# Two GELU experts weighted by tanh of half their logits' distance, expert matmuls ahead of the router's, and a new order of every queue

## The chip, the cores and the metric

The kernel runs on all 8 cores of one Trainium2 chip, each core with 8 of the 64 samples and the same program. The time is the device time of the slowest core in microseconds (us). The cores don't talk to each other.

## What is computed

An audio tower in float32: a convolutional tokenizer (three convolutions, two max-pools, one small self-attention), then two layers of attention and mixture of experts. Cut to what matters here:

```
h = tok(x)                                     # (64, 128 tokens, 64)
h = h + kv_attention(layernorm(h))
h = h + block(layernorm(h))                    # rope attention, then 8 SiLU experts, top 2
h = h + relu_attention(layernorm(h))
h = h + moe(layernorm(h))                      # 8 GELU experts, top 2

def moe(tokens):
    logits = tokens @ router_w.T               # 8 experts
    probs = softmax(logits)
    rw, re = top_k(probs, 2)
    rw = rw / maximum(rw.sum(-1), 1e-12)       # the two weights add up to 1
    combine = zeros(N, 8); combine[re] = rw
    out = tokens
    for e in range(8):
        y = gelu(tokens @ w1[e] + b1[e]) @ w2[e] + b2[e]
        out = out + combine[:, e] * y
```

## The kernel before, in words

A core's 8 samples are two units of 4 sequences, u = 0 and u = 1 (`U`, `HB`). Each unit goes through the same stages, written once as a generator `stream(u)` per engine; every `yield` is a place where the other unit may be put in between. A string of digits per engine in `ORDER` says whose turn is next (`weave`): "0" and "1" are the units, "2" is the stream of weight preparation (GpSimd, VectorE). So the order within a unit is the code's, and how the two units are interleaved on each engine is the table's. Nothing reorders it at run time: an instruction that waits holds all behind it on its engine.

TensorE also gets filler: `keep_warm` issues matmuls on zeros (L656), their number at 21 places per unit is a digit of `KEEP_WARM`; before, 49 for u0 and 57 for u1, 106 in all.

The stages that the prediction speaks of, in order of time:

- **head**: second convolution (L669, three taps of two matmuls per unit), max-pool on VectorE (L1246), ReLU on ScalarE (L990), projections to q and k (L679; their copies L993 on ScalarE and L1250 on VectorE), scores (L690), their maximum (L1255), softmax and its normalisation (L1263).
- **kv attention** (28 to 54 us): a long chain on VectorE per unit. Of its steps L1294 forms a difference of means, L1341 the normalised tokens z1; GpSimd takes deviation times weights (L540), adds (L547) and forms hz from z1 (L552).
- **rope attention** (54 to 80 us), which ends with ScalarE's copy of the transposed tokens FT (L980).
- **SiLU experts**: router matmuls (`route`, L646, 4 of 8 columns), then 11 tiles j of 2 x 2 matmuls (L843, the second of each pair with the weight's low half), a SiLU (L1073) and a product hh (L1430); three PSUM banks per unit go round, so a tile waits for the SiLU or product three halves before it. `down(q)`, for each of 4 sequences (L862, L865), then VectorE weighs (L1230) and adds up (L1237).
- **ReLU attention** (within the downs and up to about 136 us): `turn_z` L874, `project` L880/881, `scores` L888, mask L1454, values L896, sum and normalisation on VectorE (L1464 to L1184), split into high and low halves (L1476, L1479), transposition (L641), copy to FT (L1094).
- **GELU experts** (136 us to the end): router (L646); 16 matmuls per unit (L936), four for each half k of each pair of sequences p, in banks `GELU_BANKS`; 8 GELUs (L1102); 4 downs (L949, L951), each waiting for the four GELUs of its pair; weigh and add up. `route` on VectorE takes the largest logit (L1193), the distance below it (L1195), compares all pairs (L1200, L1203), counts the rank (L1206), and forms the weights: sum of ex (L1209), the picked ones (L1212), their sum (L1215), floor (L1218), reciprocal (L1221), product WT (L1224). `ex` is exp of the distance, on ScalarE (`exps`, L984). The second half of `L936` for pair p = 1 writes the bank of the router's logits, and waits until L1195 has read them (`below_ready`).

ScalarE holds one set of function tables at a time; a change shows as ACT_TABLE_LOAD.

## Time and profile before

| | us |
|---|---|
| median of 3 runs | 159.23 (159.13 to 159.54) |
| the profiled execution, its own time | 159.45 |
| its span, slowest core (core 3) | 157.7 |
| spans of the other cores | 155.9 to 157.6 |
| TensorE busy | 144.4 (92%) |
| VectorE busy | 116.7 (74%) |
| ScalarE busy | 62.9 (40%) |
| GpSimd busy | 54.1 (34%) |
| ACT_TABLE_LOADs on ScalarE | 9 |
| filler matmuls L656 | 106 |

The span is from the first to the last instruction of the slowest core; 1.75 us lie around it. Busy shares are of the span. TensorE's busy time holds its filler, so it isn't all work.

### The profile page before, as it was taken

How to read it: one execution, taken by the hardware profiler on the slowest of the kernel's cores; microseconds unless marked ns; L12 is line 12 of the kernel's file. 1: busy time of each engine (PE TensorE's matmuls, PEld its weight loads, DVE VectorE, ACT ScalarE, POOL GpSimd, SP SyncE). 2: the span in 40 equal slices, each digit the busy share in tenths (PEclk: the TensorE clock that was granted, in tenths of full speed). 3: DMA queues.
4: the chain of work that ended last, by engine and by line, in shares of the span. 5: the costliest groups of instructions: out<-in, count | busy, mean ns of one | idle time of the engine just before them, and what ended most of it. 6: DMA issues, size and time to landing. Idle time of an engine off the chain costs nothing.

```text
span 157.7 us, 2530 instructions; the slowest of 8 cores (155.9 to 157.7 us)
## 1 busy us (share of the span) xinstructions
PE 144.4 (92%) x896; PEld 106.0 (67%) x896; DVE 116.7 (74%) x310; ACT 62.9 (40%) x141; POOL 54.1 (34%) x100
## 2 busy tenths in 40 slices
PE   6798999977699969999999999999999989999970
PEld 2233537643267726878668777899999967689970
DVE  0384467799977769854749887769889697878984
ACT  3110295632112655745175646550002222199800
POOL 4371437225188570002580000000400736503672
PEclk9999999999999999999999999999999999999997
DMA  4999940000000000000000000000000000000002
GB/s 112 184 375 325 329 165 4 0 0 2 0 4 0 2 2 0 0 0 4 0 0 0 0 2 4 0 0 4 0 0 0 4 0 0 2 0 4 0 0 67
DMA packets 2364, 6.29 MB, mean 40 GB/s; under 512 B 1264, under 2 KB 1392, under 8 KB 2096
## 3 DMA queue, kind: packets, MB, share of 16 engines
q1 hardware_dynamic: 2208, 5.98, 12.9%
q10 hardware_dynamic: 144, 0.16, 0.3%
q8 instruction: 7, 0.11, 0.3%
q14 instruction: 5, 0.04, 0.1%
HBM read 5.87 MB, written 0.26 MB: 39 GB/s over the span
## 4 chain that ended last, share of the span: by engine, by line
PE 69%; DVE 20%; DMA 3%; ACT 3%; issue 3%; DVEq 0%
PE PS L843 13%; PE PS L865 8%; PE PS L656 8%; PE PS L862 5%; PE PS L806 4%; PE PS L951 4%; DMA pack_conv<-conv 3%; PE PS L785 3%; DVE h1raw L1132 3%; PE PS L936 3%; PE PS L669 3%; PE PS L646 2%; PE PS L759 2%; PE PS L795 2%; DVE hidden L1246 2%
## 5 line engine op out<-in xcount | busy, mean ns | idle before, releaser
L656 PE MATMUL PS<-zeros 128*128 128x512 bf16 x106 | 28.5, 379 | 0.0
L843 PE MATMUL PS<-FT,w13h 128*128 128x512 f32 x44 | 17.9, 407 | 0.0
L843 PE MATMUL PS<-FT,w13l 128*128 128x512 f32 x44 | 17.2, 391 | 0.0
L1430 DVE TENSOR_TENSOR hidden<-PS,gates 128x512 f32<-128x512 f32 x22 | 14.5, 686 | 3.5 <-ACT gates L1073 3.2
L865 PEld LDWEIGHTS PS<-pack_moe,hidden 128*128 128x128 f32 x128 | 17.0, 191 | 0.0
L865 PE MATMUL PS<-pack_moe,hidden 128*128 128x64 f32 x128 | 16.9, 265 | 0.0
L587 POOL TENSOR_TENSOR rstd<-var,neg_half 128x2 f32<-128x2 f32 x4 | 2.8, 701 | 38.6 <-DVE var L1176 38.6
L1073 ACT ACTIVATE gates<-PS 128x512 f32<-128x512 f32 x22 | 12.3, 599 | 9.1 <-PE PS L843 7.9
L656 PEld LDWEIGHTS PS<-zeros 128*128 128x128 bf16 x106 | 10.2, 102 | 7.0 <-issue 1.2
L1230 DVE TENSOR_TENSOR combined<-PS,WT 128x512 f32<-128x512 f32 x16 | 11.0, 688 | 3.2 <-PE PS L865 2.4
L862 PE MATMUL PS<-pack_moe,hidden 128*128 128x192 f32 (+1 forms) x48 | 12.0, 331 | 0.0
L843 PEld LDWEIGHTS PS<-FT,w13h 128*128 128x128 f32 x44 | 8.3, 188 | 2.6 <-ACT gates L1073 0.6
L1237 DVE TENSOR_REDUCE H<-combined 128x64 f32<-128x576 f32 x8 | 9.2, 1147 | 0.2
L843 PEld LDWEIGHTS PS<-FT,w13l 128*128 128x128 f32 x44 | 8.3, 188 | 1.4
L1390 DVE TENSOR_REDUCE nmx<-PS 128x4 f32<-128x512 f32 x8 | 5.5, 689 | 5.0 <-PE PS L785 5.0
L527 POOL TENSOR_TENSOR combined<-combined 128x256 f32<-128x256 f32 (+2 forms) x12 | 5.9, 502 | 9.2 <-DVE combined L1230 8.8
L951 PEld LDWEIGHTS PS<-pack_moe,hidden 128*128 128x128 f32 x64 | 8.5, 192 | 0.3
L951 PE MATMUL PS<-pack_moe,hidden 128*128 128x128 f32 x64 | 8.4, 274 | 0.0
L785 PE MATMUL PS<-hidden,ublk 128*128 128x512 f32 x16 | 8.2, 591 | 0.0
L806 PEld LDWEIGHTS PS<-va,hidden 128*128 128x128 f32 x64 | 7.8, 192 | 0.5 <-issue 0.5
L1049 ACT ACTIVATE hidden<-hidden 128x512 f32<-128x512 f32 x8 | 5.0, 630 | 7.7 <-DVE hidden L1394 7.6
L806 PE MATMUL PS<-va,hidden 128*128 128x17 f32 x64 | 7.7, 254 | 0.0
(223 smaller groups left out, 313.1 us busy)
## 6 DMA issues: line engine op xcount, KB each, us to landing
pack_moe<-moe SPq DMA_DIRECT2D x1, 1952.0 KB, 17.8
pack_att<-att SPq DMA_DIRECT2D x1, 1034.5 KB, 12.2
xw<-xtaps SPq DMA_DIRECT2D x4, 192.0 KB, 5.7
pack_const<-const SPq DMA_DIRECT2D x1, 546.0 KB, 9.3
pack_moe<-moe SPq DMA_DIRECT2D x1, 512.0 KB, 18.5
pack_tok<-tok SPq DMA_DIRECT2D x1, 386.0 KB, 7.6
pack_conv<-conv SPq DMA_DIRECT2D x1, 384.0 KB, 6.8
out<-hidden SPq DMA_DIRECT2D x4, 64.0 KB, 1.7
```

What stands on the lines that cost most here:

```text
L527: c.mark(P.tensor_tensor(tmp[u][:, q, 0:n, :], tmp[u][:, q, 0:n, :], tmp[u][:, q, n:2 * n, :], ALU.add))
L656: T.matmul(bank(u, n), zeros[:, 0:128], zeros[:, :], start=True, stop=True)
L785: T.matmul(o, ublk[u][:, t // 2, t % 2, :], kblk[u][:, t // 2, :, :], start=False, stop=True)\
L806: ins = T.matmul(bank(u, 0)[:, at:at + VW], pT[s % 2][u][:, h, :], va[u][:, s, h // (NH // NKV), :], start=True, stop=True)
L843: ins = T.matmul(bank(u, k % 3), w[:, j, n, :].bitcast(F32R), FT[u][:, :, :].bitcast(F32R), start=(m == 0), stop=(m == 1))
L862: T.matmul(o[:, es[0] * C:(es[-1] + 1) * C], hh[u][:, NE + t, q * NT:(q + 1) * NT], w2r[:, t, 0:len(es) * C], start=True, stop=False)
L865: ins = T.matmul(o[:, e * C:(e + 1) * C], hh[u][:, e, q * NT:(q + 1) * NT], w2[:, e, :], start=False, stop=(e == es[-1]))
L951: ins = T.matmul(o[:, j * 128:(j + 1) * 128], gg[u][:, j, q * NT:(q + 1) * NT], gw2[:, j, :], start=False, stop=(j == NK - 1))
L1073: A.activation(sa[j % 3][u][:, :], bank(u, 2 * j % 3), ACT.Silu).then_inc(act_ready[u], 1)
L1230: V.tensor_tensor(tmp[u][:, q, 0:NE, :], o.rearrange("p (e c) -> p e c", e=NE), WT[k - 1][u][:, q, :].unsqueeze(2).broadcast_to([128, NE, ...
L1237: return V.tensor_reduce(out=dst[:, q, :], in_=tmp[u][:, q, :, :].rearrange("p e c -> p c e"), axis=AX, op=ALU.add)
L1430: V.tensor_tensor(hh[u][:, j, :], bank(u, (2 * j + 1) % 3), sa[j % 3][u][:, :], ALU.mult)\
```

## The change

It has three parts.

1. The weights of the GELU layer (`pair_weights` on VectorE, `tanhs` on ScalarE). With d the distance of a logit below the largest and s the sum of the two picked distances (the largest one's is 0, so s is the second's), an expert's weight is (1 + tanh(d - s/2)) / 2 if its rank is under 2: half the distance of the two logits, with either sign. VectorE forms picked distances, their sum, the argument `root` and 0.5 or 0 (`half`); ScalarE's tanh stands between the GELUs of p = 0 and p = 1 where exp stood ahead of all; one VectorE instruction then gives WT. The sum of ex, the floor and the reciprocal go. The SiLU layer keeps its softmax.
2. TensorE: in the SiLU layer the first tile's matmuls stand ahead of the router's. In the GELU layer the matmuls of p = 0 wait for FT's first half alone and stand ahead of the router's, which stand ahead of p = 1.
3. `ORDER` and `KEEP_WARM` are drawn anew for TensorE, ScalarE, VectorE and GpSimd: filler 43 for u0 and 48 for u1, 91 in all. Of the 21 places per unit the last six (from the ReLU attention on) held 27 in both units, and now hold 10.

```diff
-FLOOR = (1e-9, 1e-12)
+FLOOR = 1e-9
 KEEP_WARM = (
-    "020023436430233251510",
-    "802465143304310003433",
+    "023015455340133030010",
+    "161544240234330000510",
 )
 ORDER = {
-    "gpsimd": "22222222222001101020101011222202021121120010111210100011100101110110010001000",
+    "gpsimd": "22222222222000211010010111222202021112120211101101010000110101011100101001000",
...
@@ tensor, stream, SiLU layer
-                pe.wait_ge(FT_ready[u], 1)
-                route(u, 3, W["frouter"])
                 for j in range(NJ):
                     yield
+                    if j == 0:
+                        pe.wait_ge(FT_ready[u], 1)
...
+                    if j == 0:
+                        route(u, 3, W["frouter"])
@@ tensor, stream, GELU layer
-                yield
-                pe.wait_ge(FT_ready[u], 1 + PR)
-                route(u, 0, W["grouter"])
                 for p in range(PR):
                     for k in range(2):
                         yield
+                        if k == 0:
+                            pe.wait_ge(FT_ready[u], 2 + p)
                         if p == 0 and k == 0:
                             pe.wait_ge(gw1_ready, 1)
+                        if p == 1 and k == 0:
+                            route(u, 0, W["grouter"])
+                            yield
@@ scalar
+            def tanhs(u):
+                act.wait_ge(below_ready[u], 3)
+                A.activation(ex[u][:, :, :], beats[u][:, :, 0, :], ACT.Tanh).then_inc(ex_ready[u], 1)
...
-                yield
-                exps(u, 2)
                 for p in range(PR):
+                    if p == 1:
+                        yield
+                        tanhs(u)
                     for j in range(NK):
@@ vector, behind the rank
+            def pair_weights(u, c):
+                half, root = lead[u][:, :, 0, :], beats[u][:, :, 0, :]
+                c.wait()
+                c.mark(V.scalar_tensor_tensor(out=picked[u][:, :, :], in0=rank[u][:, :, :], scalar=2.0, in1=below[u][:, :, :],
+                                              op0=ALU.is_lt, op1=ALU.mult))
+                c.wait()
+                c.mark(V.tensor_reduce(out=den[1][u][:, :], in_=picked[u][:, :, :], axis=AX, op=ALU.add))
+                yield
+                c.wait()
+                V.scalar_tensor_tensor(out=root, in0=wide(den[1][u][:, :], NE), scalar=-0.5, in1=below[u][:, :, :],
+                                       op0=ALU.mult, op1=ALU.add).then_inc(below_ready[u], 1)
+                c.mark(V.tensor_scalar(half, rank[u][:, :, :], 2.0, 0.5, ALU.is_lt, ALU.mult))
+                yield
+                dve.wait_ge(ex_ready[u], 2)
+                c.wait()
+                V.scalar_tensor_tensor(out=WT[1][u][:, :, :], in0=ex[u][:, :, :], scalar=1.0, in1=half,
+                                       op0=ALU.add, op1=ALU.mult).then_inc(weights_ready[u], 1)
```

**Place 1, VectorE in the head.** Here L1246 (now L1280) is the max-pool, L1250 (L1284) the copy of k, L1255 (L1289) the maximum of the scores; the ending _0 or _1 is the unit. Before:

```order
L1246 TENSOR_REDUCE hidden_0<-PS 128x128 x2
L1250 TENSOR_SCALAR hidden_0<-PS,pack_tok 64x256
L1255 TENSOR_REDUCE nmax_0<-PS 128x2x2
L1246 TENSOR_REDUCE hidden_1<-PS 128x128 x2
L1260 RECIPROCAL rinv_0<-rowsum_0 128x4
L1263 TENSOR_TENSOR hidden_0<-hidden_0,rinv_0 128x512
```

And now:

```order
L1280 TENSOR_REDUCE hidden_0<-PS 128x128 x2
L1280 TENSOR_REDUCE hidden_1<-PS 128x128 x2
L1284 TENSOR_SCALAR hidden_0<-PS,pack_tok 64x256
L1289 TENSOR_REDUCE nmax_0<-PS 128x2x2
L1284 TENSOR_SCALAR hidden_1<-PS,pack_tok 64x256
L1294 RECIPROCAL rinv_0<-rowsum_0 128x4
L1297 TENSOR_TENSOR hidden_0<-hidden_0,rinv_0 128x512
```

The pool of u1 moved ahead of u0's k. On TensorE likewise all 12 matmuls of both convolutions now stand in one run ahead of u0's projection, where two of u1's stood behind u0's scores.

**Place 2, TensorE and ScalarE where u1 enters the GELU layer.** L641 transposes the split tokens fhl, L656 is filler, L646 the router, L936 (now L939) the expert matmuls. TensorE before:

```order
L641 MATMUL PS<-pack_const,fhl_1 128x128 x2
L656 MATMUL PS<-zeros 128x512 x5
L641 MATMUL PS<-pack_const,fhl_1 128x128 x2
L656 MATMUL PS<-zeros 128x512 x3
L646 MATMUL PS<-pack_att,FT_1 128x8 x4
L936 MATMUL PS<-FT_1,gw1h 128x256
```

And now:

```order
L897 MATMUL PS<-gates_0 128x64 x2
L656 MATMUL PS<-zeros 128x512
L641 MATMUL PS<-pack_const,fhl_1 128x128 x2
L939 MATMUL PS<-FT_1,gw1h 128x256
L939 MATMUL PS<-FT_1,gw1l 128x256
L939 MATMUL PS<-FT_1,gw1h 128x256
L939 MATMUL PS<-FT_1,gw1l 128x256
L939 MATMUL PS<-FT_1,gw1h 128x256
L939 MATMUL PS<-FT_1,gw1l 128x256
L939 MATMUL PS<-FT_1,gw1h 128x256
L939 MATMUL PS<-FT_1,gw1l 128x256
L646 MATMUL PS<-pack_att,FT_1 128x8 x4
```

Behind it come, now, the 8 matmuls of p = 1, two downs of u1, both transpositions of u0 (L641), u1's third down, u0's 8 matmuls of p = 0 and only then u0's router; before, u0's transpositions and router stood ahead of u1's first down. ScalarE before, from the last copies of FT (L1094, now L1101) on, with the GELUs L1102 (now L1110):

```order
L1094 ACTIVATE FT_1<-PS 128x256 x2
L984 ACTIVATE ex_1<-below_1 128x32
L1102 ACT_TABLE_LOAD
L1102 ACTIVATE hidden_1<-PS,pack_att 128x256
L1094 ACTIVATE FT_0<-PS 128x256 x2
L1102 ACTIVATE hidden_1<-PS,pack_att 128x256 x7
L984 ACT_TABLE_LOAD
L984 ACTIVATE ex_0<-below_0 128x32
L1102 ACT_TABLE_LOAD
L1102 ACTIVATE hidden_0<-PS,pack_att 128x256 x8
```

And now:

```order
L1101 ACTIVATE FT_1<-PS 128x256 x2
L1110 ACT_TABLE_LOAD
L1110 ACTIVATE hidden_1<-PS,pack_att 128x256 x4
L991 ACTIVATE ex_1<-beats_1 128x32
L1110 ACTIVATE hidden_1<-PS,pack_att 128x256 x4
L1101 ACTIVATE FT_0<-PS 128x256 x2
L1110 ACTIVATE hidden_0<-PS,pack_att 128x256 x4
L991 ACTIVATE ex_0<-beats_0 128x32
L1110 ACTIVATE hidden_0<-PS,pack_att 128x256 x4
```

Three table loads became one here: tanh needs none beside GELU. The whole count stays 9, since two came in among the SiLUs: u1's exp now stands ahead of u0's last three SiLUs, with a load before it and one behind it.

**Place 3, VectorE at the end.** L1237 and L1271 are the same reduction (before and now), as are L1230 and L1264 (weighing). Before:

```order
L1237 TENSOR_REDUCE hidden_1<-combined_1 128x64
L1230 TENSOR_TENSOR combined_1<-PS,WT1_1 128x512
L1224 TENSOR_TENSOR WT1_0<-picked_0,den3_0 128x32
L1237 TENSOR_REDUCE hidden_1<-combined_1 128x64
L1230 TENSOR_TENSOR combined_0<-PS,WT1_0 128x512 x3
L1237 TENSOR_REDUCE hidden_0<-combined_0 128x64
L1230 TENSOR_TENSOR combined_0<-PS,WT1_0 128x512
L1237 TENSOR_REDUCE hidden_0<-combined_0 128x64
```

And now:

```order
L1271 TENSOR_REDUCE hidden_1<-combined_1 128x64
L1201 TENSOR_REDUCE largest_0<-PS 128x4
L1203 TENSOR_TENSOR below_0<-PS,largest_0 128x32
L1208 TENSOR_TENSOR lead_0<-below_0 128x256
L1211 TENSOR_TENSOR beats_0<-lead_0,pack_const 128x256
L1214 TENSOR_REDUCE rank_0<-beats_0 128x32
L1246 SCALAR_TENSOR_TENSOR picked_0<-rank_0,below_0 128x32
L1249 TENSOR_REDUCE den1_0<-picked_0 128x4
L1252 SCALAR_TENSOR_TENSOR beats_0<-den1_0,below_0 128x4x8
L1254 TENSOR_SCALAR lead_0<-rank_0 128x4x8
L1264 TENSOR_TENSOR combined_1<-PS,WT1_1 128x512
L1258 SCALAR_TENSOR_TENSOR WT1_0<-ex_0,lead_0 128x32
```

Behind these rows stand, now, all four weighings of u0 and three reductions. u0's chain of routing used to be spread between the weighings of u1; it now stands in one piece behind three of them.

## Rows read from the trace of the kernel before

**Rows 1.** Windows by stage: busy of PE, PEld, DVE, ACT, POOL, then clock, DMA

```profile
103.00:126.00 23.00, 23.00 (x191) 22.91 (x190) 19.03 (x49) 4.20 (x13) 4.88 (x10) 1.00 0.00 1
...
137.00:152.00 15.00, 15.00 (x120) 13.95 (x120) 12.42 (x38) 11.11 (x23) 5.74 (x12) 1.00 0.00 1
152.00:157.70 5.70, 0.91 (x9) 0.72 (x7) 3.38 (x4) 0.00 (x0) 2.79 (x8) 0.82 0.19 46
```

**Rows 2.** Timeline, TensorE, head: start, us, line, shapes, count of records

```profile
13.90 4.56 PE L669 MATMUL PS<-h,xw 64*128 64x512 f32 x20 [0.71 <-DVE h L1137]
18.63 0.70 PE L679 MATMUL PS<-hidden,pack_tok 128*128 128x256 f32 x2 [0.17 <-ACT hidden L990]
```

**Rows 3.** Timeline, VectorE, head

```profile
16.75 1.29 DVE L1246 TENSOR_REDUCE hidden<-PS 128x128 f32<-128x512 f32 x2 [3.10 <-PE PS L669]
19.37 0.49 DVE L1250 TENSOR_SCALAR hidden<-PS,pack_tok 64x256 f32<-64x256 f32 x1 [1.33 <-PE PS L679]
...
23.48 1.31 DVE L1263 TENSOR_TENSOR hidden<-hidden,rinv 128x512 f32<-128x512 f32 x1
...
28.68 0.69 DVE L1263 TENSOR_TENSOR hidden<-hidden,rinv 128x512 f32<-128x512 f32 x1
```

**Rows 4.** Timeline, GpSimd, head and kv attention

```profile
22.97 1.27 POOL L507 TENSOR_TENSOR w13l<-pack_moe,w13h 128x512 fp32r<-128x512 f32 x1
...
37.27 1.27 POOL L540 TENSOR_TENSOR hidden<-hidden,pack_att 128x512 f32<-128x512 f32 x1 [4.55 <-DVE hidden L1288]
```

**Rows 5.** Timeline, VectorE, kv attention

```profile
37.36 1.23 DVE L1294 TENSOR_TENSOR hmd<-hmean,tmean 128x32 f32<-128x32 f32 x1
```

**Rows 6.** The chain that ended last, in order of time: start, us, what

```profile
86.37 16.77 PE PS L843 x72
```

**Rows 7.** Timeline, VectorE, end of the ReLU attention

```profile
129.29 0.27 DVE L1170 TENSOR_TENSOR gates<-H,mv 128x128 f32<-128x128 f32 x1
...
132.94 0.42 DVE L1454 SCALAR_TENSOR_TENSOR gates<-PS,pack_const 128x256 f32<-128x256 f32 x1 [0.92 <-PE PS L888]
...
135.28 0.28 DVE L1479 TENSOR_TENSOR fhl<-hidden,fhl 128x128 f32<-128x128 f32 x1
```

**Rows 8.** Timeline, TensorE, u1 enters the GELU layer

```profile
131.09 1.24 PE L656 MATMUL PS<-zeros 128*128 128x512 bf16 x5
...
135.63 0.43 PE L641 MATMUL PS<-pack_const,fhl 128*128 128x128 f32 x2
...
136.55 1.05 PE L646 MATMUL PS<-pack_att,FT 128*128 128x8 f32 x8
```

**Rows 9.** Timeline, ScalarE, GELU layer

```profile
138.33 1.28 ACT L1102 ACT_TABLE_LOAD   x1
139.63 0.47 ACT L1102 ACTIVATE hidden<-PS,pack_att 128x256 f32<-128x256 f32 x1
...
146.28 3.05 ACT L1102 ACTIVATE hidden<-PS,pack_att 128x256 f32<-128x256 f32 x8
```

**Rows 10.** Timeline, VectorE, GELU layer

```profile
139.54 0.42 DVE L1200 TENSOR_TENSOR lead<-below 128x256 f32<-128x256 f32 x1
...
141.13 0.19 DVE L1215 TENSOR_REDUCE den<-picked 128x4 f32<-128x32 f32 x1
142.01 0.19 DVE L1193 TENSOR_REDUCE largest<-PS 128x4 f32<-128x32 f32 x1 [0.69 <-PE PS L646]
...
148.01 0.69 DVE L1230 TENSOR_TENSOR combined<-PS,WT 128x512 f32<-128x512 f32 x1
...
151.84 0.69 DVE L1230 TENSOR_TENSOR combined<-PS,WT 128x512 f32<-128x512 f32 x1 [0.42 <-PE PS L951]
...
154.46 1.12 DVE L1237 TENSOR_REDUCE hidden<-combined 128x64 f32<-128x576 f32 x1
```

**Rows 11.** The chain that ended last: two downs of u0

```profile
149.80 0.89 PE PS L951 x8
150.91 0.91 PE PS L951 x8
```

33 lines of the change are left out of this document (19 added, 14 removed).

## The prediction, made before the changed kernel was run

> **What bounds the kernel now.** I read the windows by stage first [rows 1]: from 103 to 126 us TensorE is busy for all 23.00 us and its weight loads for 22.91; from 137 to 152 us TensorE is busy for all 15.00 with ScalarE at 11.11 and VectorE at 12.42. The reader is to see that TensorE bounds the expert layers, and that the granted clock is 1.00 (2.4 GHz) until its work ends and 0.82 only behind that. Then the chain of waits: 16.77 us of SiLU expert matmuls in one piece [rows 6], which is 0.233 each, and at the end TensorE's downs, 1.11 us apart (149.80 to 150.91) [rows 11]; behind the last down VectorE weighs, adds up, weighs, adds up, until 154.46 + 1.12 = 155.58 [rows 10]. Last the timelines of the places that the new order touches: head, kv attention, the join of ReLU attention and GELU layer, and the end. A margin of 0.3% (0.48 us) is about what can be told from no change here.
>
> All sums are in the time of the profiled execution, 159.45 us, which is 0.22 over the median of 159.23.
>
> **The change part by part.** I walk through the new order with durations of the old rows, and note at each join how much earlier or later a thing is.
>
> *Head: +0.6.* Both convolutions are now one run of 24 matmul records. The 20 that ran together issue 0.214 us apart (4.56 less the last one's tail of 0.5, over 19) [rows 2], so the run holds TensorE until about 19.0; u0's projection, at 18.63 before, starts 0.4 later. VectorE pools u1 next, from about 18.95, for 1.29 [rows 3], before it copies u0's k: that copy moves from 19.37 to 20.27, and u0's scores, maximum and exponentials follow 0.9 later. Some comes back. The normalisation of u0 took 1.31 us where the same instruction took 0.69 for u1 [rows 3], and GpSimd ran L507 beside the first, 22.97 to 24.24 [rows 4]: VectorE sat behind it. At 24.4 it comes behind that, against another GpSimd instruction of half the length at most, so it ends 0.3 to 0.7 later than before, not 0.9. Bounds: +0.3, if it meets nothing on GpSimd, and +0.95, if it waits again. I take +0.6.
>
> *kv attention: -0.7.* In the old order u1's difference of means (L1294, 32 columns) took 1.23 us [rows 5] beside GpSimd's L540, 37.27 to 38.54 [rows 4]. Its length alone isn't shown; the nearest row of a two-input instruction that small is the 0.19 of the picked ones' sum [rows 10]. Now z1 of u0 stands ahead of it and GpSimd does hz of u0 (L552) before L540 of u1, so L540 can't stand in its way: 1.0 us less on VectorE. On the other side L540 of u1 starts only behind z1, hz and a cast, some 1.3 later, and the product that needs it comes about where it was, or 0.65 behind L547. u0's half gains 0.6 to 1.1, u1's nothing; with one filler less ahead of u0's second transposition and one less ahead of its scores, the rope attention begins 0.75 earlier. Bounds: +0.65 (the product waits behind GpSimd, nothing gained) and -1.1. I take -0.7. The Trainium skill (SBUF — State Buffer, on the pair of ports that VectorE and GpSimd share) says that the pair is an exclusive lock and the loser waits the whole instruction out; by it, any two-input instruction of VectorE can lose so, and the product of u1 (L1325) would meet L547: this term would be -0.1, and the time 158.5. The rows of 1.31 and 1.23 agree with it.
>
> *Rope attention: 0.* The same instructions in nearly the same order, one or two fillers moved.
>
> *SiLU experts: +0.55 at the end of u0's downs.* The router behind the first tile changes no sum: TensorE runs on, and the SiLU that starts 0.9 earlier had its cover. u1's first down is now four expert halves (8 matmuls, 8 x 0.233 = 1.9 us) earlier [rows 6], and these stand among the downs. The table loads that come in (exp, then SiLU again) cost ScalarE 1.28 each [rows 9]. Their cover: with both loads, the exp and itself, u0's SiLU of tile 8 ends some 3.4 us behind u1's last; TensorE needs it only behind three expert halves (1.4) and most of two downs (a down is at most 23.0 / 8 = 2.9 [rows 1]), some 6 us. Without that cover they would cost 2.6. What grows: ahead of u0's last down TensorE now also does one score step and one values step of u1 (0.22 + 0.45), and one more filler (0.21) with the router's cold start shorter by 0.2. VectorE is 0.2 quicker there, since the mask of u1 stands earlier. The z of u0's second pair, 129.29 before [rows 7], comes at about 129.9.
>
> *Join of the layers: -1.85.* u1's last split came at 135.28 [rows 7], 6.0 us behind that z, since u0's mask at 132.94 waited for scores behind five fillers (131.09, 1.24) [rows 8], and since VectorE put u0's sums and statistics between. Now three fillers stand there, so the mask comes 3.1 behind z, where it was 3.65, and behind it only the mask's 0.42 and, in short rows of 0.2 to 0.5, a cast and u0's sums stand ahead of u1's last split: 4.15 in all, against 6.0. With the +0.55 of above the last transposition of u1 ends 1.3 before the old 135.90.
>
> *GELU layer: +0.05.* Let S be that end (135.90 before) [rows 8]. Before, the last sum ended at 155.58, S + 19.7. Now: 8 matmuls 0.95, the router 0.9, p = 1 0.95. ScalarE: FT is copied by S + 0.6, the load 1.28 and four GELUs of 3.05 / 8 = 0.38 [rows 9] end at S + 3.45, and the first down can start. Two downs, 2.2: S + 5.65. Meanwhile VectorE walks u1's route: from lead to the end of the picked sum 1.78 (139.54 to 141.32), and 0.45 from the largest to lead [rows 10], with u0's last norm steps in between: the argument is ready at S + 5.2, tanh gives way to four more GELUs until S + 7.05. u0's second split comes at S + 6.85. Its transposition, then u1's third down, S + 8.25; u0's 8 matmuls and its router, S + 10.1. From there VectorE bounds: u0's chain in one piece, 0.45 + 1.78 + 0.3 for the argument and `half` = 2.55, and then what stood behind 148.01 before, 7.57 us less waits of 0.59, the larger of which is the 0.42 shown [rows 10]: S + 10.1 + 2.55 + 7.0 = S + 19.7. TensorE's last down ends at S + 16.5, no longer the bound. The instructions taken out (sum of ex, floor, reciprocal: three of 0.15 to 0.18 per unit, and one or two put in) are in these sums. The loads taken out free ScalarE for 2.56, but before, TensorE never waited for it there.
>
> Sum: +0.6 - 0.7 + 0.55 - 1.85 + 0.05 = -1.35. 159.45 - 1.35 = 158.1 for the profiled execution, **157.9** as a median.
>
> **Rivals.**
>
> *No change, 159.0.* The head keeps its full +0.95 and kv attention gives nothing, because u1, the later unit there, gains nothing; what follows stays: 159.45 + 0.95 + 0.55 - 1.85 + 0.05 = 159.15, 159.0 as a median. For it: both units meet again in the rope attention. Against it: u0 starts that.
>
> *Table switches, 159.3.* The Trainium skill (ScalarE: Activation LUTs, What ACT_TABLE_LOAD costs) states about 2.66 us for a switch, load and drain. As a mechanism here: a switch of 1.28 + 1.38 ahead of u1's first GELU would hold the first down by 1.4, and the median be 159.3. The rows speak against it: the load at 138.33 ends at 139.61 and the GELU starts at 139.63 [rows 9]. Chance 0.02.
>
> *Slower, 160.2: u0's router comes too late.* Place: TensorE's queue, u0's router behind u1's third down, which waits for four GELUs behind tanh, which waits for VectorE's eleven steps. VectorE has 9.55 us to do behind it. The old end, 155.58, is met if the router ends at 146.0; I have 144.7, and before it ended near 142. Every us later than 146.0 is one us more. If the join gives nothing and tanh comes 1 us later than I think, since u0's norm steps, which wait for GpSimd, stand ahead of the argument, the router ends at 147.0: 159.45 + 1.0 - 0.1 = 160.4, 160.2 as a median. For it: in-order queues on three engines with no slack. Against it: in my walk the argument has 0.4 to spare.
>
> *Slower, 161: the clock.* 15 fillers go in all, and the last six places lose 17. TensorE then stands still twice in the last stage, for about 0.5 and 0.9 us. If the clock fell to 1.2 GHz there, downs of 1.11 would take about twice that, three of them ahead of u0's last steps. For it: 0.82 at the end [rows 1], where TensorE had stopped. Against it: until then 1.00 through waits of 0.7 us (13.90) [rows 2].
>
> *Faster, 156.9.* The head pays +0.3, kv attention gives 1.1, VectorE's masks come 0.3 sooner.
>
> That the change doesn't do what it says is small: the orders show one table load for tanh and GELU together.
>
> **How the numbers follow.** Forecast 0.58, faster still 0.07, no change 0.13, switches 0.02, router late 0.17, clock 0.03. Faster by over 0.3%: 0.65; within 0.3%: 0.15; slower: 0.20. The range must leave out at most 0.2: from 156.6, below the fastest case, to 159.9, which takes in no change and the beginning of the late router, and leaves out most of that, and the clock. The forecast's own range is 156.9 to 158.8.
>
> **What would show it.** In the changed profile: u0's projection near 19.0 and its exponentials 0.9 late; L1328 of u1 at 0.2 us; u0's first scores within 0.4 us of 53.6 (53.7 before); TensorE busy without a gap to u0's last down; u1's last transposition near 134.6; one table load of 1.28 behind FT of u1; first down of the GELU layer 3.5 us behind that transposition; u0's router at 144.7; VectorE without waits from there to 154.3. It is wrong if the transposition isn't at least 0.8 earlier than 135.63, if tanh waits so that TensorE stands still for more than 1.5 us in the last stage, or if the end sits on TensorE's downs again.

## The result, and the profile after

The changed kernel takes **158.24 us** (median of 10 runs, 157.96 to 160.49) against 159.26 of the kernel before (10 runs, 158.96 to 160.6): a ratio of **0.9927**, 95% interval 0.9908 to 0.9946. The ratio is of undisturbed executions alone; by it the change is worth 1.2 us, by the two medians 1.0. In the profiled execution of the changed kernel one core, core 5, had a lower clock in its first 20 us (0.80 up to 12 us, 0.87 up to 20) and took 158.7 us; all rows below are of core 3, as those of before were, unless another core is named. The view of the cores (us from first to last instruction, mean granted clock):

```profile
core 3: 155.4 us, clock 0.991
core 4: 155.8 us, clock 1.000
core 5: 158.7 us, clock 0.974
```

Two traces can't be laid on each other by their own zero: the second convolution starts at 13.90 on core 3 before, at 12.87 after, and between 12.3 and 13.9 on the cores of the execution of before. So I count from that start on each core, and take the median of the eight cores. Five places, in us:

| start of the first such instruction, or as named | before | after | difference |
|---|---|---|---|
| head: VectorE's sum of u0's heads (L1281, now L1315) | 15.30 | 16.18 | +0.88 |
| rope attention: first mask matmul | 39.70 | 40.22 | +0.52 |
| SiLU layer: first router or expert matmul | 65.89 | 66.40 | +0.51 |
| end of u1's last GELU transposition | 122.07 | 121.84 | -0.23 |
| end of VectorE's last sum | 141.58 | 140.57 | -1.01 |

The last line is the result: -1.01 us, where the medians of the timed runs differ by 1.02. It is a sum of terms of both signs: head +0.88, kv attention -0.36, rope 0, SiLU layer and join -0.74, GELU layer -0.78.

TensorE's timeline of the changed kernel at the head (start, us, line, shapes, count of records; what released it):

```profile
12.87 5.42 PE L669 MATMUL PS<-h,xw 64*128 64x512 f32 x24 [0.45 <-DVE h L1145]
18.22 0.70 PE L679 MATMUL PS<-hidden,pack_tok 128*128 128x256 f32 x2
```

VectorE's timeline, head and kv attention:

```profile
18.29 1.29 DVE L1280 TENSOR_REDUCE hidden<-PS 128x128 f32<-128x512 f32 x2 [1.29 <-PE PS L669]
19.61 0.49 DVE L1284 TENSOR_SCALAR hidden<-PS,pack_tok 64x256 f32<-64x256 f32 x1
...
23.47 1.00 DVE L1297 TENSOR_TENSOR hidden<-hidden,rinv 128x512 f32<-128x512 f32 x1
...
37.02 0.18 DVE L1328 TENSOR_TENSOR hmd<-hmean,tmean 128x32 f32<-128x32 f32 x1
37.24 0.72 DVE L1332 SCALAR_TENSOR_TENSOR hmd<-hmd 128x32 f32<-128x32 f32 x1
```

and GpSimd's, beside the normalisation (L1297) and the last of these:

```profile
23.31 0.61 POOL L504 CAST w13h<-pack_moe 128x512 fp32r<-128x512 f32 x1 [4.43 <-DMA pack_moe<-moe]
24.00 1.59 POOL L507 TENSOR_TENSOR w13l<-pack_moe,w13h 128x512 fp32r<-128x512 f32 x1
...
37.18 0.73 POOL L552 TENSOR_TENSOR hidden<-H,hidden 128x256 f32<-128x256 f32 x1 [4.81 <-DVE hidden L1375]
```

The reader is to see that u0's k copy (L1284) stands right behind u1's pooling, 6.74 us behind the convolution's start where it was 5.47 [rows 2, 3], and that in the kv attention the difference of means is short now, 0.18 for 1.23 [rows 5], but its square behind it has become long, for just as long as GpSimd's L552 lasts. All eight cores show the same there: 0.18 for the difference and 0.71 to 0.72 for the square.

The normalisation of u0's head is another matter. It starts 10.60 to 10.64 us behind the convolution on all eight cores, but takes from 0.69 us (core 5) to 1.40 (core 7). Core 7's GpSimd and VectorE, then core 5's VectorE:

```profile
23.32 1.27 POOL L507 TENSOR_TENSOR w13l<-pack_moe,w13h 128x512 fp32r<-128x512 f32 x1
23.73 1.40 DVE L1297 TENSOR_TENSOR hidden<-hidden,rinv 128x512 f32<-128x512 f32 x1
27.09 0.69 DVE L1297 TENSOR_TENSOR hidden<-hidden,rinv 128x512 f32<-128x512 f32 x1
```

On each of the seven cores where it is long, it ends 0.54 to 0.56 us behind the GpSimd instruction that was running when it began: the product L507 on core 7, the cast L504 on core 3 (23.31 + 0.61 = 23.92, and 23.47 + 1.00 = 24.47). The GpSimd row names a DMA as what it waited for, so its time doesn't follow the convolution, and each core meets it at another point.

VectorE in the join and behind it: z of u0's second pair, the mask, u1's last split; then u0's route, the last products and sums:

```profile
129.54 0.28 DVE L1178 TENSOR_TENSOR gates<-H,mv 128x128 f32<-128x128 f32 x1
...
132.95 0.42 DVE L1488 SCALAR_TENSOR_TENSOR gates<-PS,pack_const 128x256 f32<-128x256 f32 x1 [1.46 <-PE PS L889]
...
133.81 0.28 DVE L1513 TENSOR_TENSOR fhl<-hidden,fhl 128x128 f32<-128x128 f32 x1
...
144.02 0.18 DVE L1201 TENSOR_REDUCE largest<-PS 128x4 f32<-128x32 f32 x1
...
146.48 0.68 DVE L1264 TENSOR_TENSOR combined<-PS,WT 128x512 f32<-128x512 f32 x1
...
152.20 1.12 DVE L1271 TENSOR_REDUCE hidden<-combined 128x64 f32<-128x576 f32 x1
```

TensorE in the GELU layer (u1's last transposition, u1's first down, u0's router, the last down):

```profile
134.15 0.44 PE L641 MATMUL PS<-pack_const,fhl 128*128 128x128 f32 x2
...
137.94 0.39 PE L952 MATMUL PS<-b2s,ones_b 96*128 96x512 bf16 x1 [0.36 <-ACT hidden L1110]
...
142.90 0.95 PE L646 MATMUL PS<-pack_att,FT 128*128 128x8 f32 x8
...
149.59 1.05 PE L954 MATMUL PS<-pack_moe,hidden 128*128 128x128 f32 x8
```

ScalarE in the GELU layer, with one table load for all its functions:

```profile
135.03 1.28 ACT L1110 ACT_TABLE_LOAD   x1
136.32 1.57 ACT L1110 ACTIVATE hidden<-PS,pack_att 128x256 f32<-128x256 f32 x4
139.09 0.23 ACT L991 ACTIVATE ex<-beats 128x32 f32<-128x32 f32 x1 [1.21 <-DVE beats L1252]
139.23 1.55 ACT L1110 ACTIVATE hidden<-PS,pack_att 128x256 f32<-128x256 f32 x4
...
146.51 0.23 ACT L991 ACTIVATE ex<-beats 128x32 f32<-128x32 f32 x1 [2.32 <-DVE beats L1252]
```

From z to u1's last split it is 4.27 us, before 5.99 [rows 7]. From the start of u1's last transposition to the end it is 153.32 - 134.15 = 19.17, before 19.95 [rows 8, 10]. VectorE has no idle time between 144.02 and the end, so it bounds the last 9.3 us; u0's router ends at 143.85 and is taken up at once. The windows of the three stages (columns as in [rows 1]):

```profile
103.00:126.00 23.00, 23.00 (x183) 22.43 (x182) 21.83 (x56) 5.18 (x14) 6.09 (x11) 1.00 0.01 1
137.00:152.00 15.00, 13.20 (x105) 12.15 (x105) 13.79 (x37) 6.46 (x19) 7.89 (x17) 1.00 0.01 1
152.00:157.70 5.70, 0.00 (x0) 0.00 (x0) 1.22 (x2) 0.00 (x0) 0.64 (x2) 0.58 0.19 46
```

In the GELU layer the roles have changed: TensorE 13.20 of 15 us for 15.00, VectorE 13.79 for 12.42, at a clock of 1.00 as before. These shares overstate it: TensorE's last down ends at 149.59 + 1.05 = 150.64, so 1.36 of the 1.80 us that it lacks lie behind its work and are no wait. That VectorE bounds the end is read from its timeline.

### The profile page after: what moved, and what is told of

It is laid out like the page before. It is cut to its first block, busy times and chain, and to the rows that moved or that the text cites. A ratio compares the mean times of both kernels' runs of the same rounds, so it can differ in the third digit from the quotient of the medians.

```text
span 158.7 us, 2503 instructions; the slowest of 8 cores (155.4 to 158.7 us)
## 1 busy us (share of the span) xinstructions
PE 143.7 (91%) x881; PEld 105.0 (66%) x881; DVE 115.9 (73%) x308; ACT 63.4 (40%) x141; POOL 54.3 (34%) x100
## 4 chain that ended last, share of the span: by engine, by line
PE 66%; DVE 19%; ACT 6%; issue 4%; DMA 3%; DVEq 0%
PE PS L842 13%; PE PS L866 8%; PE PS L863 5%; PE PS L656 5%; PE PS L624 4%; PE PS L806 4%; PE PS L669 3%; PE PS L785 3%; DMA pack_conv<-conv 3%; DVE hidden L1271 3%; PE PS L759 2%; PE PS L795 2%; DVE combined L1264 2%; ACT hidden L1009 2%; PE PS L954 2%
## 5 line engine op out<-in xcount | busy, mean ns | idle before, releaser
L656 PE MATMUL PS<-zeros 128*128 128x512 bf16 x91 | 24.2, 379 | 0.0
L656 PEld LDWEIGHTS PS<-zeros 128*128 128x128 bf16 x91 | 8.9, 102 | 6.1 <-issue 0.7
L1264 DVE TENSOR_TENSOR combined<-PS,WT 128x512 f32<-128x512 f32 x16 | 10.8, 686 | 0.9 <-PE PS L954 0.6
L1271 DVE TENSOR_REDUCE H<-combined 128x64 f32<-128x576 f32 x8 | 9.2, 1151 | 0.2
L624 PE MATMUL PS<-xw,w1s 48*128 48x512 f32 x16 | 7.1, 1064 | 1.9 <-DVE w1s L1133 1.9
L534 POOL TENSOR_TENSOR rstd<-var,neg_half 128x2 f32<-128x2 f32 (+1 forms) x6 | 5.2, 873 | 10.3 <-DVE var L1184 6.6
```

The costliest lines, as they stand in the source:

```text
L624: T.matmul(PS[:, column(n), :], w1s[r, :], xs[r, at * 512:(at + 1) * 512], start=True, stop=True)\
L656: T.matmul(bank(u, n), zeros[:, 0:128], zeros[:, :], start=True, stop=True)
L1264: V.tensor_tensor(tmp[u][:, q, 0:NE, :], o.rearrange("p (e c) -> p e c", e=NE), WT[k - 1][u][:, q, :].unsqueeze(2).broadcast_to([128, NE, ...
L1271: return V.tensor_reduce(out=dst[:, q, :], in_=tmp[u][:, q, :, :].rearrange("p e c -> p c e"), axis=AX, op=ALU.add)
```

## The experiments

First, how the mixed kernels are made. `ORDER` and `KEEP_WARM` of the two kernels have places up to which the same turns have been taken on an engine; there one string can be spliced into the other. A kernel with "the old head" has the old strings up to such a place and the new ones behind it. For all kernels the five places of above, by the same count, and the time. Each ratio is to the kernel before as run in the same batch (medians 159.26 to 159.39):

| kernel | head | rope | SiLU | u1's last GELU transposition | end | time, ratio to before (95%) |
|---|---|---|---|---|---|---|
| before | 15.30 | 39.70 | 65.89 | 122.07 | 141.58 | 1 |
| changed | 16.18 | 40.22 | 66.40 | 121.84 | 140.57 | 158.24, 0.9927 (0.9908 to 0.9946) |
| tanh_alone | 15.28 | 39.67 | 65.86 | 122.02 | 141.54 | 159.42, 1.0011 (0.9998 to 1.0024) |
| tanh_router | 15.29 | 39.68 | 65.86 | 122.43 | 146.24 | 164.51, 1.0332 (1.0309 to 1.0354) |
| exp_back | 16.07 | 40.11 | 66.28 | 121.67 | 142.37 | 160.19, 1.0060 (1.0038 to 1.0082) |
| front_before | 15.29 | 39.68 | 65.86 | 121.28 | 140.02 | 157.83, 0.9903 (0.9879 to 0.9927) |
| head_before | 15.28 | 39.32 | 65.49 | 120.91 | 139.66 | 157.37, 0.9882 (0.9862 to 0.9901) |
| hmd_first | 15.28 | 39.85 | 66.02 | 121.45 | 140.19 | 158.00, 0.9937 (0.9911 to 0.9963) |
| before_few | 15.29 | 39.68 | 65.86 | 121.65 | 141.00 | 159.69, 1.0025 (1.0008 to 1.0043) |
| after_many | 16.44 | 40.48 | 66.66 | 123.37 | 143.30 | 161.34, 1.0128 (1.0096 to 1.0160) |
| tail_new | 15.28 | 39.67 | 65.85 | 122.41 | 141.13 | 159.04, 0.9993 (0.9971 to 1.0015) |
| router_late | 16.22 | 40.25 | 66.43 | 121.93 | 141.67 | 159.16, 0.9997 (0.9979 to 1.0015) |
| head_lean | 15.28 | 39.32 | 65.50 | 122.84 | 143.51 | 161.63, 1.0154 (1.0120 to 1.0187) |

### tanh_alone: the arithmetic without the order

```diff
+            def tanhs(u):
+                act.wait_ge(below_ready[u], 3)
+                A.activation(ex[u][:, :, :], beats[u][:, :, 0, :], ACT.Tanh).then_inc(ex_ready[u], 1)
...
-                yield
-                exps(u, 2)
                 for p in range(PR):
+                    if p == 1:
+                        yield
+                        tanhs(u)
```

and `pair_weights` of the change on VectorE, one turn less per unit.

> The kernel before with the tanh weights alone: its own order of work, its own fillers, the router still ahead of the expert matmuls; only the tanh turn stands directly ahead of a stream's last four GELUs instead of the exponential ahead of its first four, and VectorE has one turn less per stream. My theory: the gain of the change is made in the join and the GELU layer, and the part of it that is the arithmetic is the start of the first GELU, which no longer stands behind the exponential's chain (u1's first GELU at 139.63 in the kernel before, 4.0 us behind the start of the last transposition; here it should start 2.2 to 3.0 us behind it). As VectorE's chain sets the end, of this 0.3 to 0.7 us arrive at the end: 158.55 to 158.95, against 159.26 before. Rival one, the whole gain is the arithmetic: 158.2. Rival two, nothing without the new order, since ScalarE now stands at the tanh for a chain on VectorE that comes late in the old order: 159.2 to 159.8.

Measured 1.0011: nothing. ScalarE's timeline of this kernel, GELU layer:

```profile
135.55 1.28 ACT L1107 ACT_TABLE_LOAD   x1
137.25 0.47 ACT L1107 ACTIVATE hidden<-PS,pack_att 128x256 f32<-128x256 f32 x1 [0.42 <-PE PS L936]
```

The two loads of `exp` are gone and the first GELU comes early, as I expected: 2.57 us behind the transposition at 134.68, before 4.00 [rows 8, 9]. But all five places stand where they stood, to 0.05 us. The old order of TensorE puts the rest of u1's expert matmuls, both transpositions of u0, its router and its first four expert matmuls ahead of u1's first down; the GELUs were 1.4 us earlier for nobody. My theory falls for this part: the arithmetic alone gives nothing, and my price for it (0.3 to 0.7) took no account of who waits for the first GELU. The time is in the range of my second rival, but not for its reason: ScalarE has no idle time ahead of either tanh (140.87 and 146.18).

### tanh_router: and the router behind the first tile, in the old order

```diff
-                yield
-                pe.wait_ge(FT_ready[u], 1 + PR)
-                route(u, 0, W["grouter"])
...
+                        if p == 1 and k == 0:
+                            route(u, 0, W["grouter"])
+                            yield
```

(on top of tanh_alone; in the SiLU layer likewise, behind tile 0).

> The kernel before with the tanh weights and with the router's matmuls moved behind the first expert tile, in both expert layers, in the old order of the two streams with the old fillers. It is the change without the redrawn order. My theory: the first GELU comes another 0.3 to 0.5 us earlier (four router matmuls and a copy less ahead of it), but u0's router now ends later and VectorE's chain with it, so that the end gains 0 to 0.4 us on the kernel with tanh alone: 158.3 to 158.9. Rival one, the redrawn order is worth nothing: 158.2 as the changed kernel. Rival two, the redrawn order is all: 159.2 and more, as ScalarE and VectorE stand in the old order at things that now come late.

Measured 164.51, a ratio of 1.0332, and 5.1 us above tanh_alone: on the side of rival two, which I had let begin at 159.2, but far beyond that. VectorE's timeline of this kernel (u0's route begins; in brackets the idle time ahead of it):

```profile
146.97 0.19 DVE L1201 TENSOR_REDUCE largest<-PS 128x4 f32<-128x32 f32 x1 [4.86 <-PE PS L646]
147.20 0.19 DVE L1203 TENSOR_TENSOR below<-PS,largest 128x32 f32<-128x32 f32 x1
```

In the old order the second half of u0's first pair comes on TensorE behind three downs of u1, and the router, now behind that, moves from 139.95 in tanh_alone to 145.98. VectorE's old order takes u0's largest logit ahead of u1's first product, so it stands for 4.86 us while three downs of u1 end on TensorE and wait for it. It is the rival "u0's router comes too late" in full: an in-order queue turns one late operand into a stop of everything. So the router can't stand behind the first tile without a redrawn order. What that place is worth within the new order, no experiment isolates.

### exp_back: the new order without tanh

```diff
-                        tanhs(u)
+                        exps(u, 2)
```

with `softmax_weights` for both layers on VectorE, one turn more per unit.

> The changed kernel with the softmax weights of the kernel before in its GELU layer, at the places of the new ones: the exponential where the tanh stands, with the table loads that it brings, and the longer chain on VectorE (a sum, a reciprocal and a product more); order, router and fillers stay. My theory: an exponential between GELUs costs a load of 1.28 us to it and one of 1.28 us back per stream; the first hides in ScalarE's idle time of 1.21 and 2.32 us ahead of the tanh, the second stands ahead of the stream's last four GELUs, so the end moves by 1.3 to 2.0 us: 159.5 to 160.2. Rival, ScalarE has room and VectorE's own chain sets the end: only its three instructions of 0.15 to 0.35 us count, +0.3 to +0.6: 158.5 to 158.8.

Measured 160.19, in the range of my theory; the end is 1.80 later than in the changed kernel, and 1.97 later if counted from u1's last transposition (142.37 - 121.67 = 20.70 for 18.73). ScalarE's timeline:

```profile
137.10 1.57 ACT L1106 ACTIVATE hidden<-PS,pack_att 128x256 f32<-128x256 f32 x4
138.69 1.28 ACT L987 ACT_TABLE_LOAD   x1
139.98 0.23 ACT L987 ACTIVATE ex<-below 128x32 f32<-128x32 f32 x1
140.23 1.28 ACT L1106 ACT_TABLE_LOAD   x1
141.52 1.57 ACT L1106 ACTIVATE hidden<-PS,pack_att 128x256 f32<-128x256 f32 x4
```

From the start of u1's first four GELUs to that of the next four it is 4.42 us, in the changed kernel 2.91 (136.32 to 139.23). The two loads are 2.56; the first hides in part where ScalarE waited for the tanh's argument (1.21 idle), the second doesn't, and 1.51 are left. The rest is VectorE's longer chain: from u0's largest logit to the end it takes 9.73 us (146.34 to 156.07) for 9.30. So tanh is worth 2.0 us in the new order and nothing in the old one.

That holds without the head too. From the SiLU layer's start to the end, old order and exp take 75.69 us, old order and tanh 75.68, new order and exp 76.09, new order and tanh 74.17. Each half needs the other.

### front_before and head_before: what the new front costs

```diff
 KEEP_WARM = (
-    "023015455340133030010",
-    "161544240234330000510",
+    "020021455340133030010",
+    "802464240234330000510",
 )
...
-        "0010011010100011011001000100100001101111011011100001101101101111010110000111100001111111111100000000"
+        "0000110110100011011001000100100001101111011011100001101101101111010110000111100001111111111100000000"
```

(head_before; the second pair is ScalarE's string. TensorE's and VectorE's are spliced likewise and not shown, GpSimd's stays the new one. front_before has the old strings of all four engines up to the SiLU layer.)

> The changed kernel with the old order and old fillers of the kernel before from the first convolution of the second stage up to the rope attention's end (TensorE up to u0's transposition ahead of the SiLU experts, ScalarE, VectorE and GpSimd to the like place), and the new order from there on. My theory: the redrawn order costs 0.9 us in the head and gives back 0.4 us in the kv attention, and nothing in between makes up for it, so that the SiLU layer starts 0.4 us earlier against the second convolution and everything behind it moves with it: 157.8 against 158.24. Rival one: the layers behind are tuned to their entry (u1's share of the rope attention that is left over), and the gain is lost there: 158.2 to 158.4. Rival two: u1 comes later at the join than the new order has it, 158.5 and more.

> The changed kernel with the old order and fillers in the head alone (second convolution to the third one), and the new order from the kv attention on. My theory: head and kv attention are two terms of their own, +0.9 and -0.4 us, so undoing the head alone gives u0's head sums back 0.9 us and keeps the kv attention's gain: 157.35 us (SiLU layer's start 0.9 us earlier against the second convolution than in the changed kernel). Rival: the two are one term, the new kv order only takes back slack that the new head has made, and the SiLU layer starts as with the whole old front, 0.5 us earlier: 157.8. Second rival: it starts as in the changed kernel, since something else (GpSimd's products, u1's half) sets the kv attention: 158.2.

157.83 and 157.37, both as my theory had them to 0.03 us. The head and the kv attention are two terms: with the old head and the new kv attention, the rope attention starts at 39.32, 0.38 ahead of before, and the SiLU layer 0.40 ahead; what was gained at its start arrives at the end (139.66 against 140.57, 0.91). So head_before, old head and new rest, beats both kernels: 1.9 us under the one before.

The traces say what the head's loss is made of. On all cores of the changed kernel, exp_back and router_late the normalisation starts 10.6 us behind the convolution and the first sum comes 4.5 behind its end: at 15.78 to 15.82 where it meets nothing on GpSimd, and at up to 16.79 where it does. In the old head it starts at 9.57 and is held up too (0.69 to 1.65 us in the kernel before), but the sum stands at 15.28 unless the normalisation ends later than 10.8: some 0.5 us of slack take the wait in. So 0.5 of the 0.9 us is the order's own price, and 0.4 is a wait on GpSimd that was hidden before, as a median of cores that each meet it differently.

### hmd_first: the operation that gets longer beside GpSimd

```diff
+                c.mark(V.tensor_scalar(tmean[u][:, :], tsum[u][:, :], scale, 1.0 / C, ALU.mult, ALU.mult))
+                c.wait()
+                c.mark(V.tensor_tensor(hmd[u][:, :].rearrange("p (b h) -> p b h", b=HB),
...
+                c.mark(V.scalar_tensor_tensor(out=hmd2[u][:, :], in0=hmd[u][:, :], scalar=HC / (HC - 1), in1=hmd[u][:, :],
...
                 V.scalar_tensor_tensor(out=hdev[u][:, :, :].rearrange("p (k g) d -> p k g d", k=2), in0=raw, scalar=scale,
```

> The kernel with the old front and the new rest, and in it one change: VectorE makes the means' differences and their squares (two operations on 128x32 with both operands in the local memory, 0.18 us each alone) ahead of the deviations, on which GpSimd's product of 1.27 us waits, instead of behind them, where the first took 1.23 us beside that product, in both streams. My theory: those two operations can't run beside GpSimd's, for as long as that lasts, which costs 1.05 us in each stream; ahead of it both take 0.2 us, the deviations come 0.6 us later, and of the net 0.45 us per stream some 0.4 to 0.9 us arrive at the rope attention: 156.9 to 157.4 against 157.83. Rival: the long time moves to the next operation on VectorE that reads two operands (as in the changed kernel, where it moved from the difference to its square, 0.72 us), or ScalarE's squares are the later ones: 157.7 to 158.1.

Measured 158.00, no gain on front_before; the rope attention starts 0.17 later. VectorE of this kernel, u1:

```profile
35.97 0.19 DVE L1325 TENSOR_TENSOR hmd<-hmean,tmean 128x32 f32<-128x32 f32 x1
36.19 0.19 DVE L1329 SCALAR_TENSOR_TENSOR hmd<-hmd 128x32 f32<-128x32 f32 x1
36.30 0.48 DVE L1331 SCALAR_TENSOR_TENSOR hidden<-PS,scol,hmean 128x256 f32<-128x256 f32 x1
36.70 0.17 DVE L1336 TENSOR_REDUCE hmss<-hmd 128x4 f32<-128x32 f32 x1
36.90 1.25 DVE L1339 TENSOR_SCALAR hvar<-hmss 128x4 f32<-128x4 f32 x1
```

and its GpSimd:

```profile
36.86 1.27 POOL L541 TENSOR_TENSOR hidden<-hidden,pack_att 128x512 f32<-128x512 f32 x1 [4.82 <-DVE hidden L1331]
```

Both operations are short now, but a later one, a TENSOR_SCALAR with one operand of 4 columns, takes 1.25 us in their place. My theory, that operations with two local operands are hit, was too narrow; the rival held, and more widely than I had put it. The Trainium skill (SBUF — State Buffer, SBUF: two separate sides) names for VectorE's side both operations with two SBUF inputs and those in a two-port performance mode, and says that the loser waits until the other's instruction is over; the 1.25 beside 1.27 agrees with it, though no row shows an operation's mode. Moving the wait saved nothing here. That a chain with nothing to do on VectorE during GpSimd's 1.27 us would gain is not shown.

### before_few, after_many, head_lean: the filler

```diff
-    "020023436430233251510",
-    "802465143304310003433",
+    "020023436430233030010",
+    "802465143304310000510",
```

(before_few; after_many is the reverse on the changed kernel, head_lean has six zeros at the end of both strings of head_before.)

> The kernel before with 17 filler matmuls less, in the places of the join and the GELU layer alone, so many as the changed kernel has there (10 for 27); nothing else. My theory: most of them stood in waits, but three stand 0.6 us behind the split that u0's transposition waits for, and five at u1's last splits; TensorE comes 0.6 us earlier to u0's router, for which VectorE waits 0.69 us. With the clock at full the end comes 0.3 to 0.7 us earlier: 158.6 to 159.0. Rival one, the fillers keep the clock: without them the granted clock falls at the join or in the GELU layer, and the time rises to 160 and more. Rival two, they are all hidden: 159.3.

> The changed kernel with 17 filler matmuls more in the join and the GELU layer, the counts of the kernel before. My theory: in the new order those ahead of u1's GELU matmuls (3), of the last transposition (3 for 1) and of u0's (5 for 0) stand on TensorE's path and not in a wait, at 0.22 us each; 0.7 us of them come through to the end: 158.7 to 159.2. Rival one, the granted clock of the changed kernel suffers from having few, and gains from more: 157.9 or less. Rival two, hidden: 158.2.

> The kernel with the old head and the new rest (157.37), without the ten filler matmuls that the new order keeps in the join and the GELU layer. In the changed kernel 17 fillers more cost 3.1 us, 0.18 us each. My theory: the ten that are left stand mostly in waits for VectorE (six of them ahead of u0's second z transposition and its scores), so that taking them away gives 0.0 to 0.4 us on a core whose clock holds; but in the join TensorE then idles, and as in the kernel before with 17 less, the granted clock of some cores falls (there to 0.69 from 137 to 142 us, 1.6 us at the end of those cores), which as the slowest core decides makes 158.0 to 158.9. Rival: the clock holds, as the new order has its GELU matmuls closer together: 156.9 to 157.4.

**before_few** is two results in one. The view of its cores:

```profile
core 3: 155.8 us, clock 1.000
core 4: 158.1 us, clock 0.987
core 5: 155.9 us, clock 1.000
```

Five cores end 0.6 earlier than before, the gain I had worked out; cores 2, 4 and 7 end 1.0 to 1.6 later than those five, and as the slowest core decides, the time is 159.69, a ratio of 1.0025, between my theory (159.0 at most) and the first rival (160 and more). The windows of core 4:

```profile
132.00:137.00 5.00, 3.87 (x25) 2.86 (x25) 3.81 (x22) 0.77 (x2) 2.95 (x6) 0.98 0.01 2
137.00:142.00 5.00, 4.95 (x28) 4.70 (x29) 3.41 (x14) 3.44 (x8) 0.38 (x1) 0.68 0.00 0
142.00:147.00 5.00, 5.00 (x42) 4.85 (x42) 4.19 (x15) 4.94 (x10) 1.88 (x4) 1.00 0.01 3
```

TensorE does 28 records in 5 us at 0.68 there, and core 0, at 1.00, does 37. The fillers of the old join held the clock, at a price of 0.6 us.

**after_many**: 161.34, and I had 159.2 at most. By the five places, 1.27 us come in between the SiLU layer's start and u1's transposition and 1.20 behind it, 0.15 for each of the 17, where one lasts 0.22: in the new join and GELU layer most of them are on TensorE's way. The rest to 3.1 is the head (0.26 later, with nothing changed there: by the median the normalisation is held up 0.26 longer by GpSimd) and the slowest core (core 1, 160.4 us, where the median is 158.4; its clock was 0.83 from 25 to 35 us, long before the added fillers, and no run shows why).

With these two the fillers stand as a third condition. From the SiLU layer's start to the end it is 75.69 us before and 75.14 in before_few, 74.17 in the changed kernel and 76.64 in after_many: with the old number of fillers the new order is slower than the old one.

**head_lean**: 161.63, worse than I expected. All eight cores lose the clock (mean 0.943 to 0.978, in head_before 0.992 to 1.000), from the join on. The windows of core 1:

```profile
126.00:132.00 6.00, 3.56 (x20) 2.84 (x18) 5.22 (x24) 1.14 (x5) 2.88 (x5) 0.77 0.00 0
132.00:137.00 5.00, 4.13 (x18) 3.96 (x19) 2.58 (x14) 1.68 (x6) 0.82 (x2) 0.50 0.00 0
137.00:142.00 5.00, 5.00 (x24) 4.82 (x23) 2.44 (x14) 2.73 (x5) 1.92 (x4) 0.50 0.01 2
```

0.50 is the lower of the two levels, 1.2 GHz. With its ten fillers the same kernel (head_before) shows 1.00 from 126 to 150 us on all eight cores. So the number matters to both sides: 17 more cost 3.1 us on the changed kernel, ten less cost 4.3 on head_before.

### tail_new: the GELU layer's order alone

The old strings up to the transpositions ahead of u1's GELU experts, the new ones from there:

```diff
 KEEP_WARM = (
-    "023015455340133030010",
-    "161544240234330000510",
+    "020023436430233251010",
+    "802465143304310003310",
 )
```

> The changed kernel with the old order (and the old fillers) up to the transpositions ahead of u1's GELU experts, and the new order from there on: of the redrawn order the GELU layer's part alone, with the tanh weights and the router behind the first tile. My theory: the gain has two halves, one from the start of the SiLU layer to u1's last GELU transposition (0.74 us shorter in the changed kernel by the cores' medians) and one behind it (0.78 us shorter), and each stands without the other; so this kernel reaches u1's transposition as the kernel before does and gains the 0.8 us behind it: 158.5. Rival one: the GELU layer's gain needs the new join, in which u0's join work is done late and u1's early (VectorE's turns of u0 are moved behind u1's), and the seam costs something: 159 and more. Rival two: all the gain is behind the seam: 158.1.

By the places, the layer behind the seam takes 18.72 us, as in the changed kernel (18.73), so its gain stands alone. But u1 is transposed at 122.41, 0.34 later than in the kernel before: the seam costs, as the first rival had it. The profiled execution ends 0.45 earlier than before; the timed runs don't show it (159.04 where I had 158.5; 0.9993, 0.9971 to 1.0015). It doesn't separate the halves as cleanly as I wanted: the join's gain alone is measured in no experiment.

### router_late: u0's router one down later

```diff
-        "100000110111001100011111100010010011010010001110111000000001011111111100010001000000",
+        "100000110111001100011111100010010011010010001110111000000001011111111100010010000000",
```

> The changed kernel with one step of TensorE moved: u0's router in the GELU layer stands behind u1's last down projection instead of ahead of it, 1.03 us later by the trace (143.85 to 144.9). It tests the rival of the prediction that u0's router comes too late. My theory: VectorE takes u0's router up at once where it stands now (it is busy until 144.02), so 0.9 us later it waits 0.7 to 0.9 us at it, with u1's last product, all of u0's weights and products queued behind, and the end moves by 0.6 to 0.9 us: 158.8 to 159.1. Rival: VectorE has slack at u0's products (TensorE's downs come 1.1 us apart and VectorE takes 0.69 us for one), and the end moves by 0.3 us or less: 158.2 to 158.5.

159.16, just above my range; by the places 1.10 later at the end, 1.01 of it behind u1's transposition. VectorE's timeline:

```profile
145.44 0.19 DVE L1201 TENSOR_REDUCE largest<-PS 128x4 f32<-128x32 f32 x1 [0.90 <-PE PS L646]
```

0.90 us idle where there was none, and all of it arrives. Of the places on TensorE, u0's router stands at the last one at which it costs nothing.

## Why the prediction was right, and where it was off

The forecast was 157.9 with a gain of 1.35 us; measured were 158.24 and 1.0 to 1.2. The sign and the size were right, the places of the gain were not. Up to u1's last transposition the prediction has 0.6 - 0.7 + 0.55 - 1.85 = -1.40, and behind it +0.05; measured were -0.23 and -0.78. It had named as a sign of being wrong that this transposition comes less than 0.8 earlier. Counted from the convolution it came 0.23 earlier by the cores' medians and 0.45 on core 3 (135.63 - 13.90 = 121.73 before, 134.15 - 12.87 = 121.28 after), so that sign was there; the 1.48 that the two rows differ by hold 1.03 of an earlier start of the convolution. 1.17 us were missed ahead of it, and 0.83 came in behind it that nothing in the sum had priced. That the total fits is in this part luck. Term by term:

- **Head, +0.6: measured +0.88** by the cores' medians, 0.69 on core 3. Two steps were off. u0's k copy came 1.27 later, not 0.9: u1's pool waits for the end of the convolution's last matmul (5.42 us behind its start), where I had it start 0.4 before that. And "it ends 0.3 to 0.7 later" took one GpSimd instruction at one place for all cores: without any, the normalisation ends 1.04 later (10.26 to 11.30), and with it up to 1.75 later (core 7). The sum came out within the bounds because of the 0.5 us of slack behind it that I didn't have. head_before shows that the whole term arrives at the end.
- **kv attention, -0.7: measured -0.36.** The step that failed is "L540 can't stand in its way: 1.0 us less on VectorE". L540 doesn't, but L552, put ahead of it, does, with 0.72 us to the next operation: the two took 1.42 before and 0.90 now, 0.5 less and not 1.0. (The 0.19 that I took for the length of a two-input instruction is that of a sum with one input; the difference alone takes 0.18, so this did no harm.) I had named the rule of the Trainium skill (SBUF — State Buffer, SBUF: two separate sides), by which the term was -0.1; the trace lies halfway: the wait came back, in another place and at a shorter GpSimd instruction than I had named there.
- **Rope attention, 0:** 26.19 us before, 26.18 after, between the second and the third of the five places.
- **SiLU experts, +0.55 at z: measured 0.96** on core 3 (from the layer's start to z of u0's second pair: 129.29 - 79.88 = 49.41 before, 129.54 - 79.17 = 50.37 after). TensorE is full up to the last down, as predicted, and shows no idle time at the two extra loads. That down ends 1.16 later (46.21 and 47.37 behind the layer's start), and VectorE's way from there to z is 0.20 shorter, as predicted. So the added work ahead of u0's last down was under-counted, 0.68 for 1.16. By the spacing of its matmuls the score step takes 0.49 where I had 0.22, the values step 0.39 for 0.45, the fillers 0.20. The 88 up matmuls take 21.27 for 20.96, of which 0.08 stands at each of three changes from a down back to them, which I had priced at nothing. Some 0.2 come back at the downs and the router. No experiment isolates these.
- **Join, -1.85: measured -1.72** (5.99 to 4.27). The size is right, its parts are not: the mask came 3.41 behind z, not 3.1, and the way from it to the split took 0.86, not 1.05.
- **GELU layer, +0.05: measured -0.78.** The step that failed is "u0's second split comes at S + 6.85", and with it u0's router at S + 10.1. The splits were there at S + 5.2 and S + 6.0 (139.61 and 140.40, with S = 134.42, 0.27 behind the transposition's start as in the prediction), so u0's transpositions went in at once behind u1's second down, and the router ended at S + 9.4. VectorE took it up at S + 9.6 (144.02), 0.5 earlier than predicted. Its chain took 2.55 as predicted (to 146.57) and the rest 6.75 for 7.0: 0.75 of gain not foreseen, and the rest of the 0.83 is rounding.

Of the **rivals**: the late router was the right danger. router_late puts it 1.13 us later behind u1's transposition (median of the cores) and loses 1.01 there, so VectorE is late from 144.0 in this trace on; I had put the point at 146.0, where the old end would be met, and between the two the gain is eaten; tanh_router shows the full stop. The rival of the table switches is refuted: the load ends at 136.31 and the GELU starts at 136.32, and in exp_back each switch costs 1.28. The Trainium skill (ScalarE: Activation LUTs, What ACT_TABLE_LOAD costs) gives about 2.66 us for a switch with its drain; the measurement decides. The clock rival was priced at 0.03 as if far away. In the changed kernel the clock is 1.00 from 126 to 150 us on all eight cores, but with ten fillers less (head_lean) it is 0.62 to 0.95 from 126 to 132 us and 0.50 to 0.62 from 132 to 137, over the eight cores. The argument "1.00 through waits of 0.7 us" was too weak for the 0.03 that it carried.

The head of the new order differs by up to 0.37 us between kernels in which it is the same (16.07 to 16.44), while the old head is 15.28 to 15.30 in all: that is the wait on GpSimd above, which the old head's slack takes in. What stays open: what the router's place behind the first tile is worth by itself, what the join's order gains without the rest, and which VectorE operations a GpSimd instruction holds up and which not.

## What to carry to other kernels

Ask of every operation made earlier who waits for it: tanh in place of exp made the first GELU 1.4 us earlier and the kernel no faster, and was worth 2.0 us once the order let TensorE use it. Where all queues are in order, a late operand's place in the **consumer's** queue sets its price: the same router cost 0, 1.0 or 5 us. And judge a redrawn order by stages, counted from a common event: this one carried a loss of 0.9 us at its front that only a splice of the old front and the new rest showed, and that was free to take back. A total near the forecast says little: here the gain was forecast ahead of a point and came for the most part behind it.
